# Straight programs instead of loops on four engines of a graph layer with a mixture-of-experts layer behind it

## The chip, the cores and the metric

The kernel runs on one core of a Trainium2 chip. TensorE (PE in the rows) multiplies, VectorE (DVE), ScalarE (ACT) and GpSimd (POOL) do the rest of the arithmetic, SyncE (SP) issues most of the transfers; each engine runs its own instruction stream, and semaphores order them. The metric is the device time of the launch in microseconds (us), lower is better.

## The reference

10,000 nodes with 512 numbers each go through two residual layers. The computation, cut to what matters:

```
x = x + relu(segment_sum(norm * (layernorm(x) @ W.T + b)[row], col))        # 2,500 edges and 10,000 self loops
t = layernorm(x)
p = softmax(t @ gate_w.T); top 4 of 16 experts, softmax of the four values  # weight of each expert per node
x = x + sum_e combine[:, e] * (gelu(t @ re_w1[e] + re_b1[e]) @ re_w2[e] + re_b2[e])
      + mean_j (gelu(t @ se_w1[j] + se_b1[j]) @ se_w2[j] + se_b2[j])        # 2 shared experts
```

All in float32. The kernel splits each float32 operand of a product into a high and a low part and does three passes (high x high, low x high, high x low).

## The kernel before, in words

The first 165 us read the edge lists, sum the edges of each target node into a table in HBM (`edge_sums`), and turn and split the weights. Then the nodes are worked off in G = 20 groups of J = 4 tiles of P = 125 nodes. For a group g the work is:

- SP loads the group into one of XS = 4 buffers `x_tile` (`load`, L318). VectorE takes its statistics (`stats1`, L954), GpSimd works out the scale and bias (`ln1`) and fetches the table's rows (`fetch`, L515), ScalarE normalises into `z_tile` (L642), VectorE adds the edges (`add_edges`, L961).
- The tile is turned without TensorE: VectorE transposes 32x32 blocks into `z_blocks` (`z_turn`, L976), SP moves the blocks to their places with 16 transfers (`move_z`, L334), ScalarE writes the high part (`z_high`, L665), VectorE the low part (`z_rest`, L982).
- TensorE does the graph layer (`gnn`, L1319), VectorE adds it to x (`residual1`, L996) and takes statistics (L1001); GpSimd `ln2`; ScalarE normalises; TensorE transposes (L1300).
- TensorE does the first product of the experts (`ffn1`, L1345); the gate's logits (L709, turned by TensorE in L1325) go through a chain of short VectorE instructions (`gate_probs` and `gate_combine`, L1029 to L1077), each waiting for the one before it, that ends with the weights of the experts, `comb`.
- TensorE turns `comb` (`turn_comb`, L1384), spreads it over the rows of the experts (L1396), VectorE weighs the hidden values (L1013) and splits them (L1018), TensorE does the second product (`ffn2`, L1372), VectorE adds it to x (`residual2`, L1007), SP stores (`store`, L325).

The groups overlap: the body for group g on VectorE does the statistics of group g+2, the gate of g, the graph residual of g+1, then `z_turn` of g+2, and at its end `z_rest` of g+2. The next body starts with `stats1` (L954) and the gate of its group. TensorE's body for g does ffn1 of g, `turn_comb` of g, the graph layer of g+1 and ffn2 of g, in the order written in the program. What orders the engines is the text of the five programs alone; there is no scheduler.

`pipeline` writes such a program: a start, the bodies of groups 0 and 1, then 16 bodies, then the last two. TensorE has its 16 middle bodies written out. VectorE, ScalarE and GpSimd run them as a loop (L269) of four passes with four bodies each; the numbers that semaphore waits compare with, and some addresses, are then kept in registers. The passes of VectorE, ScalarE and GpSimd are groups 2 to 5, 6 to 9, 10 to 13 and 14 to 17. SP has a loop of its own (L371) over groups 0 to 15.

Of the kernel before, what the change touches and what calls it, by code (L numbers as in the profile page):

```python
# [45 lines left out]
def gnn_moe(nc, x, src, dst, gnn_w, gnn_b, gate_w, re_w1, re_b1, re_w2, re_b2, se_w1, se_b1, se_w2, se_b2, out):  # L46
# [9 lines left out]
    G = T // J  # L56
# [11 lines left out]
    XS = 4  # L68
# [8 lines left out]
    with ctx:  # L77
# [177 lines left out]

            return XS * k + u, u % XS, k + u // XS

        def pipeline(eng, first, body, last, unrolled=False):


            first()
            for u in range(2):
                body(0, u)
            if unrolled:
                for k in range((G - 4) // XS):
                    for u in range(2, 2 + XS):
                        body(k, u)
            else:
                with eng.Fori(0, (G - 4) // XS) as k:  # L269
                    for u in range(2, 2 + XS):  # L270
                        body(k, u)
            for u in range(G - 2, G):
                last(0, u)

# [20 lines left out]
        def _(sp):  # L295
# [69 lines left out]
            def body(k, u):  # L365
                move_z(k, u + 2)
                store(k, u)
                load(k, u + XS)

            first()  # L370
            with sp.Fori(0, (G - XS) // XS) as k:  # L371
                for u in range(XS):
                    body(k, u)
            for u in range(G - XS, G - 1):
# [790 lines left out]
        def _(pe):  # L1165
# [138 lines left out]
            def gnn(k, u, j, steady=True):  # L1304
                g, _, _ = steps(k, u)
                pe.wait_ge(zT_lo_ok, J * (g + 1) if steady else J * g + j + 1)
                if steady:
                    if j < 3:
                        pe.wait_ge(act_done, 6 * (g - 1) + 4 + j)
                    else:  # L1310
                        pe.wait_ge(x1_done, J * g + 1)
                elif u == 1:
                    pe.wait_ge(x1_done, J)
                elif j == 3:
                    pe.wait_ge(x1_done, 1)
                n = 0
                for lhs, rhs in passes(zT_hi, zT_lo, wg_hi, wg_lo):
                    for c in range(KC):
                        op = t.matmul(ps[0:P, BANK[5 + j], :], lhs[:, j, c, 0:P], rhs[:, c, :], start=n == 0, stop=n == 3 * KC - 1)  # L1319
                        n += 1  # L1320
                op.then_inc(gnn_done, 1)
# [6 lines left out]
            def ffn1(k, u, m):  # L1328
                g, _, _ = steps(k, u)
                pos = (m + 1) % (MC + 1)  # L1330
                if pos == 0:
                    pe.wait_ge(xT_lo_ok, J * (g + 1))
                    after(pe, out_ready, J * (g - 1) + 1)
                    pe.wait_ge(x1_done, J * (g + 1) + (0 if u else 2))
                elif pos == 1:
                    after(pe, out_ready, J * (g - 1) + 4)
                elif pos >= 3:
                    pe.wait_ge(act_done, 6 * g + pos - 1)
                if m == 1:
                    pe.wait_ge(act_done, 6 * g + 1)  # L1340
                    after(pe, h_lo_ok, 6 * (g - 1) + 2)
                n = 0
                for lhs, rhs in ((w1_hi, xT_hi), (w1_lo, xT_hi), (w1_hi, xT_lo)):
                    for c in range(KC):
                        op = t.matmul(ps[:, BANK[pos], 0:GN], lhs[:, c, m, :], rhs[:, c, :, :].rearrange("p j q -> p (j q)"),  # L1345
                                      start=n == 0, stop=n == 3 * KC - 1)
                        if m == 1 and n == 0:
                            turn_logits()
                        n += 1
                op.then_inc(ffn1_done, 1)  # L1350
# [14 lines left out]
            def ffn2_rest(k, u, j):  # L1365

                g, _, _ = steps(k, u)
                for m in range(MC):
                    if j == 0:
                        pe.wait_ge(h_lo_ok, 6 * g + 3 + m)  # L1370
                    for n, (lhs, rhs) in enumerate(passes(h_hi, h_lo, w2_hi, w2_lo)):
                        op = t.matmul(ps[0:P, BANK[9 + j], :], lhs[:, m, j * P:(j + 1) * P], rhs[:, m, :],  # L1372
                                      start=False, stop=m == MC - 1 and n == 2)
                op.then_inc(ffn2_done, 1)
# [5 lines left out]
            def turn_comb(k, u):  # L1380
                g, _, _ = steps(k, u)
                pe.wait_ge(gated, GATE * (g + 1))
                for j in range(J):
                    op = t.transpose(ps[:, SMALL, j * P:(j + 1) * P], comb[0:P, j, :], ident[0:P, 0:P])  # L1384
                op.then_inc(comb_turned, 1)

            def spread_comb(k, u, m):

                g, _, _ = steps(k, u)
                if m == 0:  # L1390
                    pe.wait_ge(h_lo_ok, 6 * g + 2)
                if m >= 2:
                    pe.wait_ge(weighed, J * g + m - 1)
                else:
                    after(pe, weighed, J * (g - 1) + m + 3)
                t.matmul(ps[:, SPREAD[m % 2], 0:GN], expert_of[:, m, :], h_hi[:, MC, :],  # L1396
                         start=True, stop=True).then_inc(spread, 1)
# [16 lines left out]
            def body(k, u, more=2):  # L1414
                ffn1(k, u, MC)
                ffn1(k, u, 0)
                for m in range(1, MC):
                    ffn1(k, u, m)
                turn_comb(k, u)
                if more and u:  # L1420
                    gnn(k, u + 1, 0)
                spread_comb(k, u, 0)
                spread_comb(k, u, 1)
                if more and u:
                    gnn(k, u + 1, 1)

                early = not more
                if early:
                    ffn2_start(k, u, 0, more)
                spread_comb(k, u, 2)  # L1430
                if early:
                    ffn2_start(k, u, 1, more)
                spread_comb(k, u, 3)
                if more:
                    gnn(k, u + 1, 2)
                    gnn(k, u + 1, 3)
                if early:
                    ffn2_rest(k, u, 0)
                else:
                    ffn2(k, u, 0, more)  # L1440
                if early:
                    ffn2_rest(k, u, 1)
                else:
                    ffn2(k, u, 1, more)
                if more:
                    turn_xn(k, u + 1, 0)
                    turn_xn(k, u + 1, 1)
                ffn2(k, u, 2, more)
                if more:
                    turn_xn(k, u + 1, 2)  # L1450
                    turn_xn(k, u + 1, 3)
                ffn2(k, u, 3, more)

            pipeline(pe, first, body, lambda k, u: body(k, u, more=G - 1 - u), unrolled=True)


_INS = ["x", "src", "dst", "L0_gnn_W", "L0_gnn_b", "L0_ffn_gate_w", "L0_ffn_re_w1", "L0_ffn_re_b1", "L0_ffn_re_w2",
# [20 lines left out]
```

## Time and profile before

| | us |
|---|---|
| median of 3 runs | 1006.54 (1004.63 to 1007.6) |
| the profiled execution | 1009.4 |
| its span, first to last instruction | 1007.7 |
| TensorE busy in the span | 919.6 (91%) |
| VectorE busy | 715.3 (71%) |
| ScalarE busy | 414.3 (41%) |
| GpSimd busy | 364.9 (36%) |

The span is what the trace covers; the launch's own time lies 1.7 us above it in this execution. Times in the rows are counted from the span's start. A row of the timeline names the instruction's start, how long it took, its engine, the line in the program, what it writes and reads, how many instructions stand in it, and in brackets how long the engine sat idle before it and what ended that idle time ("issue": nothing that the profile shows).

### The profile page before, as it was taken

Reading aid. Unit: us, or ns where it says so; the run is one execution under the profiler, and the core shown is the slowest. Engines: PE = TensorE matmul, PEld = TensorE weight load, DVE = VectorE, ACT = ScalarE, POOL = GpSimd, SP = SyncE. Lnnn points to the kernel's source line nnn. Section 1 sums busy time; section 2 is a strip of 40 time slices with the busy share of each in tenths; the row PEclk is TensorE's granted clock in tenths of the full one; section 3 lists DMA queues with packets and bytes.
Section 4 is the critical chain, followed back from the end, with each engine's and each line's share of the span. In section 5 each row is a group of like instructions: output and inputs, shape, how many; then the busy total and the mean of one; then the engine's idle time right before and its main releaser. Section 6 shows DMA issues by size and latency. Waiting matters only on the chain.

```text
span 1007.7 us, 13843 instructions
## 1 busy us (share of the span) xinstructions
PE 919.6 (91%) x4224; PEld 739.7 (73%) x4224; DVE 715.3 (71%) x1603; ACT 414.3 (41%) x697; POOL 364.9 (36%) x705
## 2 busy tenths in 40 slices
PE   4458288999999999989999999999999999999997
PEld 4347166788787787878878777787777888788885
DVE  6867766676967769587686857769676686876644
ACT  3353235353444534436244343434444254353331
POOL 8887745324152241423414243241522414231010
PEclk9578778999999999999999999999999999999999
DMA  6855240143151432505234151331514224132111
GB/s 162 181 149 130 61 113 10 25 109 90 43 133 22 111 77 56 132 4 128 42 92 96 39 131 29 103 91 43 132 22 112 46 86 116 27 81 46 38 42 42
DMA packets 88734, 80.40 MB, mean 80 GB/s; under 512 B 39475, under 2 KB 76339, under 8 KB 83664
## 3 DMA queue, kind: packets, MB, share of 16 engines
q1 hardware_dynamic: 62904, 70.12, 27.3%
q0 software_dynamic: 25760, 9.42, 4.5%
q8 instruction: 34, 0.56, 0.2%
q14 instruction: 36, 0.29, 0.1%
HBM read 55.06 MB, written 25.60 MB: 80 GB/s over the span
## 4 chain that ended last, share of the span: by engine, by line
PE 44%; DVE 23%; SPq 11%; issue 8%; POOL 8%; DMA 5%; ACT 2%; DVEq 0%; POOLq 0%
PE ps L1319 15%; PE ps L1345 12%; SPq L334 11%; PE ps L1372 10%; DMA z_tile<-z_blocks 3%; DVE h_lo L1018 3%; DVE z_blocks L976 3%; DVE zT_lo L982 2%; DVE x_tile L996 2%; DVE st L954 2%; POOL x_tile L428 2%; PE ps L1300 2%; PE ps L1363 2%; DVE hid L1013 2%; PE ps L1396 1%
## 5 line engine op out<-in xcount | busy, mean ns | idle before, releaser
L489 POOL TENSOR_TENSOR sc<-st 125x4 f32<-125x4 f32 x40 | 10.6, 264 | 509.5 <-DVE st L1001 353.3
L1372 PE MATMUL ps<-w_hi,h_hi 128*125 128x512 f32 x320 | 126.3, 395 | 1.1 <-DVE h_lo L1018 1.1
L1372 PE MATMUL ps<-w_lo,h_hi 128*125 128x512 f32 x320 | 126.2, 394 | 0.0
L1372 PE MATMUL ps<-w_hi,h_lo 128*125 128x512 f32 x320 | 125.9, 393 | 0.0
L1007 DVE TENSOR_TENSOR x_tile<-ps,x_tile 125x512 f32<-125x512 f32 x80 | 54.6, 682 | 99.2 <-PE ps L1372 99.2
L515 POOL DMA_INDIRECT u_tile<-edge_sums,row_idx x80 | 103.2, 1290 | 36.3 <-issue 36.3
L651 ACT ACTIVATE xn_tile<-x_tile,sc 125x512 f32<-125x512 f32 x80 | 58.7, 806 | 138.4 <-POOL sc L543 138.4
L1345 PE MATMUL ps<-xT_hi,w_hi 128*128 128x500 f32 x400 | 113.3, 397 | 2.1 <-DVE xT_lo L988 1.4
L1345 PE MATMUL ps<-xT_hi,w_lo 128*128 128x500 f32 x400 | 107.7, 391 | 0.0
L1345 PE MATMUL ps<-xT_lo,w_hi 128*128 128x500 f32 x400 | 107.1, 389 | 0.0
L683 ACT ACTIVATE h_hi<-hid 128x500 fp32r<-128x500 f32 x80 | 48.3, 624 | 127.5 <-DVE hid L1013 127.5
L1319 PE MATMUL ps<-wg_hi,zT_hi 128*125 128x512 f32 x320 | 92.8, 413 | 0.6 <-DVE x_tile L996 0.6
L1319 PE MATMUL ps<-wg_hi,zT_lo 128*125 128x512 f32 x320 | 91.2, 408 | 0.0
L1319 PE MATMUL ps<-wg_lo,zT_hi 128*125 128x512 f32 x320 | 89.5, 402 | 0.0
L1345 PEld LDWEIGHTS ps<-xT_hi,w_hi 128*128 128x128 f32 x400 | 74.1, 189 | 19.1 <-ACT logits_f L709 3.4
L1345 PEld LDWEIGHTS ps<-xT_hi,w_lo 128*128 128x128 f32 x400 | 75.7, 189 | 16.0
L1345 PEld LDWEIGHTS ps<-xT_lo,w_hi 128*128 128x128 f32 x400 | 75.2, 188 | 15.7
L996 DVE SCALAR_TENSOR_TENSOR x_tile<-ps,x_tile 125x512 f32<-125x512 f32 x80 | 54.9, 686 | 33.2 <-PE ps L1319 32.5
L988 DVE TENSOR_TENSOR xT_lo<-ps,xT_hi 128x500 fp32r<-128x500 f32 x80 | 50.6, 674 | 37.1 <-ACT xT_hi L671 34.6
L665 ACT ACTIVATE zT_hi<-z_tile 128x512 fp32r<-128x512 f32 x72 | 39.6, 620 | 85.2 <-DMA z_tile<-z_blocks 85.2
L1319 PEld LDWEIGHTS ps<-wg_hi,zT_lo 128*125 128x125 f32 x320 | 61.5, 192 | 16.7
L1319 PEld LDWEIGHTS ps<-wg_lo,zT_hi 128*125 128x125 f32 x320 | 60.8, 190 | 16.6
(208 smaller groups left out, 1785.4 us busy)
## 6 DMA issues: line engine op xcount, KB each, us to landing
z_tile<-z_blocks SPq DMA_DIRECT2D x288, 64.0 KB
x_tile<-in_x SPq DMA_DIRECT2D x20, 896.0 KB
out<-x_tile SPq DMA_DIRECT2D x19, 896.0 KB
edge_sums<-sums SPq DMA_DIRECT2D x4, 672.0 KB
x_tile<-in_x SPq DMA_DIRECT2D x20, 104.0 KB
out<-x_tile SPq DMA_DIRECT2D x19, 104.0 KB
edge_sums<-sums SPq DMA_DIRECT2D x4, 448.0 KB
u_tile<-edge_sums,row_idx POOLq DMA_INDIRECT x80
```

Of the source, the lines that this page charges most:

```text
L334: sp.dma_start(z_cols[32 * q:32 * (q + 1), :, a, :, :].rearrange("p c j r -> p c (j r)"), z_blocks[32 * a:32 * (a + 1), :, :, :].rearrange ...
L515: gp.indirect_dma_start(u_tile[0:P, j, :], None, table, bass.IndirectOffsetOnAxis(row_idx[0:P, j:j + 1], 0), bounds_check=table_end, oob_i ...
L651: sc.activation(xn_tile[0:P, j, :], x_tile[slot][0:P, j, :], ACT.Identity, bias=sc2[0:P, 11, j:j + 1], scale=sc2[0:P, 9, j:j + 1]).then_in ...
L665: sc.activation(zT_hi[:, :, c, :].rearrange("p j (a r) -> p a j r", r=32), z_cols[:, c, :, :, :], ACT.Copy).then_inc(zT_hi_ok, 1)
L683: sc.activation(h_hi[:, m, :], hid[:, m, :], ACT.Copy).then_inc(h_hi_ok, 1)
L976: v.transpose(z_blocks[:, :, j, :], z_tile[:, j, :].rearrange("p (b f) -> p b f", f=32)).then_inc(z_blocked, 1)
L988: v.tensor_tensor(xT_lo[:, :, j, :], ps[:, TR[j % 2], 0:KC * P].rearrange("p (c q) -> p c q", q=P), f32(xT_hi[:, :, j, :]), ALU.subtract). ...
L996: v.scalar_tensor_tensor(out=x_j, in0=ps[0:P, BANK[5 + j], :], scalar=0.0, in1=x_j, op0=ALU.max, op1=ALU.add).then_inc(x1_done, 1)
L1007: v.tensor_tensor(x_j, ps[0:P, BANK[9 + j], :], x_j, ALU.add).then_inc(out_ready, 1)
L1319: op = t.matmul(ps[0:P, BANK[5 + j], :], lhs[:, j, c, 0:P], rhs[:, c, :], start=n == 0, stop=n == 3 * KC - 1)
L1345: op = t.matmul(ps[:, BANK[pos], 0:GN], lhs[:, c, m, :], rhs[:, c, :, :].rearrange("p j q -> p (j q)"), start=n == 0, stop=n == 3 * KC - 1)
L1372: op = t.matmul(ps[0:P, BANK[9 + j], :], lhs[:, m, j * P:(j + 1) * P], rhs[:, m, :], start=False, stop=m == MC - 1 and n == 2)
```

## The change

The four loops are written out. `pipeline` loses its choice and always writes the 16 middle bodies one behind the other, and SP's `Fori` becomes a Python `range`. No instruction of the arithmetic and no transfer is added, removed or reordered. With constants known, the instructions that worked out semaphore values and addresses in registers are no longer there, nor are the branches.

```diff
-        def pipeline(eng, first, body, last, unrolled=False):
+        def pipeline(eng, first, body, last):
...
-            if unrolled:
-                for k in range((G - 4) // XS):
-                    for u in range(2, 2 + XS):
-                        body(k, u)
-            else:
-                with eng.Fori(0, (G - 4) // XS) as k:
-                    for u in range(2, 2 + XS):
-                        body(k, u)
+            for k in range((G - 4) // XS):
+                for u in range(2, 2 + XS):
+                    body(k, u)
...
             first()
-            with sp.Fori(0, (G - XS) // XS) as k:
+            for k in range((G - XS) // XS):
                 for u in range(XS):
                     body(k, u)
...
-            pipeline(pe, first, body, lambda k, u: body(k, u, more=G - 1 - u), unrolled=True)
+            pipeline(pe, first, body, lambda k, u: body(k, u, more=G - 1 - u))
```

VectorE, the end of the loop before: `z_rest` of the last body of a pass (L982), the counter, and the branch.

```order
526 L1007 TENSOR_TENSOR x_tile<-ps,x_tile 125x512
527 L988 TENSOR_TENSOR xT_lo<-ps,xT_hi 128x4x125 x2
528 L1007 TENSOR_TENSOR x_tile<-ps,x_tile 125x512
529 L982 TENSOR_TENSOR zT_lo<-z_tile,zT_hi 128x4x4x32 x4
530 L269 REGISTER_ALU
531 L269 COMPARE_AND_BRANCH
```

The head of the same loop, to which that branch goes: register instructions (ISA, REGISTER_ALU), the statistics of the next group (L954), the gate's first instruction (L1029).

```order
212 L269 ISA
213 L249 ISA
214 L954 BN_STATS st<-x_tile 125x6 x4
215 L249 ISA
216 L1028 REGISTER_ALU
217 L1029 COPY lg<-ps 125x4x16
```

VectorE in the changed kernel, the same place between group 5 and group 6 (its lines have numbers lower by 5: L977 is `z_rest`, L949 `stats1`, L1024 the gate's first instruction).

```order
417 L1002 TENSOR_TENSOR x_tile<-ps,x_tile 125x512
418 L983 TENSOR_TENSOR xT_lo<-ps,xT_hi 128x4x125 x2
419 L1002 TENSOR_TENSOR x_tile<-ps,x_tile 125x512
420 L977 TENSOR_TENSOR zT_lo<-z_tile,zT_hi 128x4x4x32 x4
421 L949 BN_STATS st<-x_tile 125x6 x4
422 L1024 COPY lg<-ps 125x4x16
423 L1026 TENSOR_REDUCE gs<-lg 125x4
```

The counter, the branch and the register instructions are gone; `stats1` follows `z_rest` in the stream, as it did inside a pass.

SP before, the end of its loop: one store's and one load's transfers with the register instructions for their addresses, the counter, the branch.

```order
80 L325 ISA
81 L325 DMA out<-x_tile 13x2048
82 L318 ISA
83 L318 DMA x_tile<-in_x 112x2048
84 L318 ISA
85 L318 DMA x_tile<-in_x 13x2048
86 L371 REGISTER_ALU
87 L371 COMPARE_AND_BRANCH
```

SP in the changed kernel between two bodies.

```order
66 L320 DMA out<-x_tile 112x2048
67 L320 DMA out<-x_tile 13x2048
68 L313 DMA x_tile<-in_x 112x2048
69 L313 DMA x_tile<-in_x 13x2048
70 L329 DMA z_tile<-z_blocks 32x4x128 x16
```

The transfers and their order are the same; only what worked out their addresses and the branch is left out.

## Rows read from the trace of the kernel before

**Rows 1.** TensorE's waits from 165 us on: us in total, times, longest.

```profile
PE ps L1384 <- DVE comb L1077: 9.2, 11, 2.7
```

**Rows 2.** TensorE's timeline, `turn_comb` of groups 2, 5 to 7, 9, 10, 13 to 15, 17, 19.

```profile
261.45 0.65 PE L1384 MATMUL ps<-ident,comb 125*128 125x125 f32 x4 [0.45 <-DVE comb L1077]
...
388.43 0.65 PE L1384 MATMUL ps<-ident,comb 125*128 125x125 f32 x4 [0.17 <-DVE comb L1077]
433.32 1.09 PE L1384 MATMUL ps<-ident,comb 125*128 125x125 f32 x4 [2.71 <-DVE comb L1077]
476.23 0.59 PE L1384 MATMUL ps<-ident,comb 125*128 125x125 f32 x4
...
560.48 0.65 PE L1384 MATMUL ps<-ident,comb 125*128 125x125 f32 x4
605.08 0.65 PE L1384 MATMUL ps<-ident,comb 125*128 125x125 f32 x4 [2.62 <-DVE comb L1077]
...
732.45 0.65 PE L1384 MATMUL ps<-ident,comb 125*128 125x125 f32 x4 [0.21 <-DVE comb L1077]
776.35 0.65 PE L1384 MATMUL ps<-ident,comb 125*128 125x125 f32 x4 [1.93 <-DVE comb L1077]
819.47 0.65 PE L1384 MATMUL ps<-ident,comb 125*128 125x125 f32 x4
...
902.79 0.59 PE L1384 MATMUL ps<-ident,comb 125*128 125x125 f32 x4
...
985.85 0.59 PE L1384 MATMUL ps<-ident,comb 125*128 125x125 f32 x4
```

**Rows 3.** VectorE's waits from 165 us on: us in total, times, longest.

```profile
DVE st L954 <- issue: 6.8, 3, 2.4
...
DVE gt L1056 <- DVE gs L1053: 1.2, 4, 0.3
DVE gt L1069 <- DVE gt L1066: 0.9, 4, 0.2
```

**Rows 4.** VectorE's timeline around the end of the first pass of its loop.

```profile
419.68 2.50 DVE L982 TENSOR_TENSOR zT_lo<-z_tile,zT_hi 128x512 fp32r<-128x512 f32 x4 [2.54 <-ACT zT_hi L665]
424.38 2.47 DVE L954 BATCH_NORM_STATS2 st<-x_tile 125x6 f32<-125x512 f32 x4 [2.21 <-issue]
```

**Rows 5.** Line L269 (the loop's own instructions), 400 to 440 us: engine, ns, start.

```profile
L269 ACTq COMPARE_BRANCH  x1: 45/45/45, 419.1 to 419.1; - x1
L269 ACTq FUSED_REGOPS  x1: 68/68/68, 419.4 to 419.4; - x1
...
L269 DVEq COMPARE_BRANCH  x1: 63/63/63, 421.3 to 421.3; - x1
L269 DVEq FUSED_REGOPS  x1: 62/62/62, 424.2 to 424.2; - x1
```

**Rows 6.** Busy us by engine around `turn_comb` of group 6; PEclk third from the end.

```profile
432.00:437.00 5.00, 3.67 (x12) 3.09 (x13) 4.46 (x10) 3.67 (x6) 0.00 (x0) 0.66 0.00 0
```

**Rows 7.** VectorE's timeline, statistics to `comb`: group 1 (written out), group 5 (in the loop).

```profile
210.30 2.46 DVE L954 BATCH_NORM_STATS2 st<-x_tile 125x6 f32<-125x512 f32 x4
...
218.59 0.36 DVE L1077 TENSOR_TENSOR comb<-gt,gs 125x192 f32<-125x192 f32 x1
...
379.74 2.46 DVE L954 BATCH_NORM_STATS2 st<-x_tile 125x6 f32<-125x512 f32 x4
...
388.02 0.36 DVE L1077 TENSOR_TENSOR comb<-gt,gs 125x192 f32<-125x192 f32 x1
```

**Rows 8.** Timeline, the moves of z on SP and ScalarE's first use: inside SP's loop, behind it.

```profile
363.26 10.29 SPq L334 DMA_DIRECT2D z_tile<-z_blocks  x16
...
376.66 2.20 ACT L665 ACTIVATE zT_hi<-z_tile 128x512 fp32r<-128x512 f32 x4 [5.05 <-DMA z_tile<-z_blocks]
...
919.51 10.25 SPq L334 DMA_DIRECT2D z_tile<-z_blocks  x16
...
931.34 2.20 ACT L665 ACTIVATE zT_hi<-z_tile 128x512 fp32r<-128x512 f32 x4 [3.47 <-DMA z_tile<-z_blocks]
```

## The prediction

> **What bounds the kernel now.** I read TensorE's waits first. From 165 us on, past the start, its one long wait is for `comb`, the last result of the gate on VectorE: 9.2 us in 11 waits [rows 1]. TensorE's work is otherwise back to back, so the question is what makes `comb` late, and where.
>
> The timeline of `turn_comb`, one start per group, gives the length of a group as the distance of two starts [rows 2]. Three kinds are to be seen.
>
> - From group 17 to 19 two groups take 83.06 us, 41.53 each, with no wait: what TensorE's own work needs.
> - Inside the passes of the loop: groups 2 to 5 take (388.43 - 261.45) / 3 = 42.33 us each, groups 7 to 9 (560.48 - 476.23) / 2 = 42.13, groups 10 to 13 (732.45 - 605.08) / 3 = 42.46. Over these 8 distances 338.60 / 8 = 42.33 us, with waits for `comb` of up to 0.45 us.
> - Into the first group of a new pass (6, 10, 14): 44.89, 44.60 and 43.90 us, with waits of 2.71, 2.62 and 1.93 us, 7.26 of the 9.2.
>
> Why the second kind is above 41.53 is read from the chain through the moves of z. SP issues 16 transfers at 363.26, ScalarE can use them at 376.66 [rows 8], VectorE splits them (four instructions, 2.50 us [rows 4]), takes the statistics at 379.74 and ends `comb` at 388.02 + 0.36 = 388.38 [rows 7], and TensorE starts `turn_comb` at 388.43 [rows 2]. Each step begins as the one before ends, so a group is limited by this chain, about 0.8 us over TensorE's own work. Whatever is put into it on VectorE is paid in full.
>
> VectorE's waits then show what is put in between passes: `stats1` (L954) stands idle three times for "issue", 6.8 us in all, longest 2.4 [rows 3]. The timeline has one: 2.21 us idle after `z_rest`, before 424.38 [rows 4]. The rows of the loop's own line say what it is: VectorE's branch is at 421.3, the first instruction behind it, at the loop's head, at 424.2, 2.9 us later; ScalarE's branch is at 419.1 and its successor at 419.4 [rows 5]. So VectorE's branch back, and only VectorE's, costs nearly 3 us; the last `z_rest` instruction, still running, hides about 0.7 of it, and 2.21 us of idle time are left.
>
> Two pages of the Trainium skill speak of this and disagree. "Runtime: NRT & Kernel Launch", section "Instruction fetch mechanics", says that instructions are read ahead in a straight line and that a taken branch out of the two blocks held must first fetch its target. "Advanced Engine Details and Errata", section "Control Flow Timing", gives a compare-and-branch about 108 ns. By the first the whole VectorE gap goes with the branch and the sum below stands; by the second three branches are worth an estimated 0.3 us. VectorE's branch in this trace agrees with the first, ScalarE's, about 0.3 us, is nearer the second.
>
> **The change part by part.**
>
> *VectorE's three branches back.* I price them by group lengths, since idle time on VectorE is not yet time of the kernel. Without the branch the groups should be like their neighbours, 42.33. The three take 44.89 + 44.60 + 43.90 = 133.39 us, against 3 x 42.33 = 126.99: 6.4 us less. The 6.8 us of idle time on VectorE [rows 3] agree. What is late next is the chain itself, and its 42.33 is already counted.
>
> *TensorE's clock.* Around `turn_comb` of group 6 the mean granted clock is 0.66 over 5 us [rows 6]: part of the stretch at 1.2 GHz, after TensorE had stood 2.71 us; the four transposes take 1.09 us where they otherwise take 0.65 [rows 2]. The lengths that begin there are 476.23 - 433.32 = 42.91 us and, behind the wait of group 14, 819.47 - 776.35 = 43.12, against 42.33: together 1.4 us. With the long waits gone nothing in the middle part leaves TensorE idle for more than 0.5 us, and I take this 1.4 as gained too. Its bounds are 0 (the clock falls anyway) and 1.4.
>
> *Branches of ScalarE, GpSimd and SP.* Priced at nothing. ScalarE's is covered by four instructions of `z_high` (2.20 us [rows 8] against 0.3 [rows 5]). GpSimd's and SP's are not in these rows; bounded by ScalarE's 0.3 and by VectorE's 2.9 each, three times. GpSimd's work before the branch ends in values for a group two bodies later, and SP's next work is the moves, issued when VectorE is done with the blocks. Neither is what TensorE waits for in rows 1. I take 0.
>
> *Register instructions.* Each wait in the loop has one ahead of it. If they cost, the gate, some 17 dependent instructions, would show it. From the start of the statistics to the start of the last gate instruction it is 218.59 - 210.30 = 8.29 us in group 1, which is written out, and 388.02 - 379.74 = 8.28 us in group 5, in the loop [rows 7]. So they run beside the arithmetic: 0.
>
> *The small gaps.* In the loop the gate has a gap of 0.2 to 0.3 us four times at L1056 and four times at L1069, 1.2 + 0.9 = 2.1 us [rows 3]: once a pass each, so they belong to a place in the program and not to its data. In a program of another length such places fall elsewhere. Between none (2.1 us gained) and one in each of the 16 groups (16 x 0.26 = 4.2, so 2.1 lost) I take 0.2 gained, since a part of each is slack.
>
> *SP's moves.* The same 16 transfers with the same constant addresses. First issue to first use is 376.66 - 363.26 = 13.4 us in the loop and 931.34 - 919.51 = 11.8 us behind it [rows 8], where no fetch of table rows runs beside it. So the distance follows the traffic, and that stays. 0, bounds below in the rivals.
>
> Sum: 6.4 + 1.4 + 0.2 = 8.0 us. On the profiled execution, 1009.4, that is 1001.4 us. The median of the runs, 1006.54, lies 2.9 below it, and the measured time is such a median: 998.5 us, 0.8% less.
>
> **The rivals.**
>
> *A. The chain comes under TensorE's own work.* If freeing four engines of their registers shortened the chain by 0.8 us a group, every group from 2 to 17 would take 41.53: (902.79 - 261.45) - 15 x 41.53 = 18.4 us less, 988 us. For it: the last groups do run so [rows 2]. Against it: the gate takes the same time in both forms [rows 7]. Half of it would be 993.
>
> *B. The gap is not the branch.* If fetching the program costs VectorE the same in a straight stream, the stalls of nearly 3 us turn up elsewhere and the time stays near 1006. For it: the written-out stream must be fetched too, and is longer than the loop's. Against it: `stats1` waits for "issue" three times only [rows 3], all at branches, though groups 0, 1, 18 and 19 are written out on VectorE already. The second of the two rules above would also end here: branches worth 0.3 us, 1006.2, by an estimate; a trace of this branch speaks against it.
>
> *C. Half of it.* The 6.8 us go, but the chain meets the next late thing, ScalarE's part or the moves, in the group behind, and the clock falls in other places: 3.5 to 5 us gained, 1002.
>
> *D. Slower: the moves of z and the fetch meet worse.* GpSimd's and SP's streams change, so the fetch of table rows can start some tenths earlier and lie more fully on the moves. The price is read from the two distances above, 13.4 with the fetch beside and 11.8 without: another 1.6 us in each of 16 groups would be 25.6, less 8.0: 1024 us. From 0.5 us per group on it turns the sign. Against it: both start from VectorE's instructions, whose distance the change leaves.
>
> **How the numbers follow.** The forecast has 0.73, with a range of its own of 996 to 1001; A 0.08, B 0.07, C 0.08, D 0.04. What can be told from no change is about 0.3%, 3 us: faster means under 1003.5. The forecast and A are faster, and about seven in eight of C: 0.88. B and the rest of C are the same: 0.08. D is slower: 0.04. The range reaches up over C and down half way into A: 994 to 1003.
>
> **What would show it.** In the changed kernel `stats1` has no idle time for "issue", and the line of the loop has no rows. TensorE's waits for `comb` fall from 9.2 to about 2.5 us, none over 0.7. The lengths into groups 6, 10 and 14 are 42 to 42.8 us, and the granted clock stays at 1.00 from 200 us to 990. The gate's length from statistics to `comb` stays 8.3 to 8.6, with gaps of 0.2 to 0.3 at changing lines. The moves keep their 13.4 us to first use. It is wrong if gaps of 2 us turn up inside the straight streams (B), if the groups fall to 41.53 (A), or if the moves take over 13.9 us (D).

## The result and the profile after

The changed kernel takes 993.42 us (median of 4 runs, 993.09 to 994.24), the kernel before beside it 1006.01 (4 runs, 1004.63 to 1007.6): ratio 0.9876, 95% interval 0.9858 to 0.9893, 12.6 us less. It is faster as forecast, but by more than the 8.0 us of the sum, and below the range of 994 to 1003. The profiled execution took 993.45 us (span 991.7), against 1009.4 before: 16.0 us. The two accounts differ since the profiled execution of before was longer than any of the four beside it.

The line numbers of the changed kernel are 5 lower. TensorE's waits from 165 us on (in total, times, longest), those of its matmuls and then those of its weight loads:

```profile
PE ps L1379 <- DVE comb L1072: 0.2, 1, 0.2
...
PEld ps L1379 <- DVE comb L1072: 2.7, 6, 0.6
```

The 9.2 us in 11 waits [rows 1] are 0.2 us in one; those of the weight loads were 14.4 us in 13 before. The starts of `turn_comb` that answer to [rows 2], of groups 2, 5 to 7, 9, 10, 13 to 15 and 17:

```profile
261.11 0.65 PE L1379 MATMUL ps<-ident,comb 125*128 125x125 f32 x4
...
386.48 0.65 PE L1379 MATMUL ps<-ident,comb 125*128 125x125 f32 x4
428.25 0.59 PE L1379 MATMUL ps<-ident,comb 125*128 125x125 f32 x4
469.94 0.59 PE L1379 MATMUL ps<-ident,comb 125*128 125x125 f32 x4
...
553.43 0.59 PE L1379 MATMUL ps<-ident,comb 125*128 125x125 f32 x4
595.01 0.59 PE L1379 MATMUL ps<-ident,comb 125*128 125x125 f32 x4
...
720.49 0.65 PE L1379 MATMUL ps<-ident,comb 125*128 125x125 f32 x4 [0.19 <-DVE comb L1072]
762.23 0.59 PE L1379 MATMUL ps<-ident,comb 125*128 125x125 f32 x4
803.81 0.59 PE L1379 MATMUL ps<-ident,comb 125*128 125x125 f32 x4
...
886.84 0.59 PE L1379 MATMUL ps<-ident,comb 125*128 125x125 f32 x4
```

Into groups 6, 10 and 14 it is now 41.77, 41.58 and 41.74 us. The distances that were 42.33 are (386.48 - 261.11) / 3 = 41.79, (553.43 - 469.94) / 2 = 41.75 and (720.49 - 595.01) / 3 = 41.83. They fell too, and this is what the sum did not have. At the place of [rows 4], VectorE's timeline has no idle time between `z_rest` and `stats1`:

```profile
417.04 2.50 DVE L977 TENSOR_TENSOR zT_lo<-z_tile,zT_hi 128x512 fp32r<-128x512 f32 x4 [1.96 <-ACT zT_hi L660]
419.46 2.46 DVE L949 BATCH_NORM_STATS2 st<-x_tile 125x6 f32<-125x512 f32 x4
```

Its waits for the rest of the middle part hold one row for "issue", at another line; those of [rows 3] are gone, the small gaps in the gate too. The row that is left stood in before as well, with 2.5 us in 7:

```profile
DVE xT_lo L983 <- issue: 3.6, 10, 0.4
```

The line of the loop [rows 5] has no rows left. TensorE is busy all through the two windows around `turn_comb` of group 6 (the columns of [rows 6]), at full clock:

```profile
427.00:432.00 5.00, 5.00 (x25) 3.85 (x24) 4.61 (x10) 3.50 (x6) 0.00 (x0) 1.00 0.00 0
432.00:437.00 5.00, 5.00 (x23) 3.94 (x22) 4.08 (x7) 1.21 (x2) 0.00 (x0) 1.00 0.01 3
```

The gate of group 5 [rows 7] takes 386.07 - 377.77 = 8.30 us from the first statistics to the last instruction, where it took 8.28:

```profile
377.77 2.46 DVE L949 BATCH_NORM_STATS2 st<-x_tile 125x6 f32<-125x512 f32 x4
...
386.07 0.36 DVE L1072 TENSOR_TENSOR comb<-gt,gs 125x192 f32<-125x192 f32 x1
```

And the moves that end just ahead of group 5's gate [rows 8] are used for the first time 374.69 - 361.67 = 13.0 us after their first issue, where it was 13.4. (They carry z of group 6, but what they hold up is the gate of group 5, and I call them the moves of group 5 here and below.)

```profile
361.67 10.27 SPq L329 DMA_DIRECT2D z_tile<-z_blocks  x16
...
374.69 2.20 ACT L660 ACTIVATE zT_hi<-z_tile 128x512 fp32r<-128x512 f32 x4 [4.67 <-DMA z_tile<-z_blocks]
```

The page sums it up in the row of the chain that ended last. Of before, then of after:

```profile
PE 44%; DVE 23%; SPq 11%; issue 8%; POOL 8%; DMA 5%; ACT 2%; DVEq 0%; POOLq 0%
```

```profile
PE 70%; DVE 12%; POOL 5%; issue 4%; SPq 4%; DMA 3%; ACT 1%; POOLq 0%; DVEq 0%
```

TensorE's own work is now most of what sets the time.

**Where the 16.0 us of the two profiled executions are.** All of it lies in the lengths into groups 2 to 17: 683.5 us before, 667.6 after.

| lengths | before | after | less | counted in the forecast |
|---|---|---|---|---|
| into 6, 10, 14 (a branch) | 133.39 | 125.09 | 8.3 | 6.4 |
| into 7 and 15 (clock low after the stall) | 86.03 | 83.27 | 2.8 | 1.4 |
| the other eleven | 464.10 | 459.20 | 4.9 | 0.2 |

The last row holds for this pair of executions only. Two more profiles of the changed kernel were taken later, e13 and e17 below, and of the three, after has the shortest groups. Against the same profile of before they give 7.8 and 8.0 us in the first row, 2.7 and 2.6 in the second, but 2.9 and 1.3 in the third.

### The profile page after: what moved, and what is told of

Read it like the earlier page. It is cut to its first block, busy times and chain, and to the rows that moved or that the text cites. A ratio compares the mean times of both kernels' runs of the same rounds, so it can differ in the third digit from the quotient of the medians.

```text
span 991.7 us, 12587 instructions
## 1 busy us (share of the span) xinstructions
PE 912.0 (92%) x4224; PEld 737.5 (74%) x4224; DVE 716.2 (72%) x1603; ACT 414.6 (42%) x697; POOL 364.0 (37%) x705
## 4 chain that ended last, share of the span: by engine, by line
PE 70%; DVE 12%; POOL 5%; issue 4%; SPq 4%; DMA 3%; ACT 1%; POOLq 0%; DVEq 0%
PE ps L1340 22%; PE ps L1314 19%; PE ps L1367 18%; SPq L329 4%; PE ps L1295 3%; PE ps L1358 3%; PE ps L1391 2%; PE ps L1236 1%; DMA z_tile<-z_blocks 1%; DVE h_lo L1013 1%; DVE z_blocks L971 1%; DVE zT_lo L977 1%; DMA x_tile<-in_x,node_u 1%; DVE x_tile L991 1%; PE ps L1379 1%
## 5 line engine op out<-in xcount | busy, mean ns | idle before, releaser
L983 DVE TENSOR_TENSOR xT_lo<-ps,xT_hi 128x500 fp32r<-128x500 f32 x80 | 50.6, 674 | 37.3 <-ACT xT_hi L666 33.7
```

What stands on the lines that cost most here:

```text
L983: v.tensor_tensor(xT_lo[:, :, j, :], ps[:, TR[j % 2], 0:KC * P].rearrange("p (c q) -> p c q", q=P), f32(xT_hi[:, :, j, :]), ALU.subtract). ...
```

## The experiments

Medians of one kernel differ between comparisons: the changed kernel took 993.4 us in the first, 996.65 and 996.13 in two later ones on other chips, where before took 1006.0, 1007.1 and 1006.3. So I compare times within a comparison, and the gain of the whole change is 12.6, 10.5 or 10.2 us. Before's runs scatter by about ±4 us, those of the changed kernel by ±0.5 to ±1.6. Ratios are against before on the same chip, with their 95% interval.

### Which engine: one written out, or all but one (first chip, before 1007.31)

Theory: the gain is VectorE's branches. Rival: it comes from the streams of the others too.

`e1_dve_only`: only VectorE written out.

```diff
-            pipeline(dve, first, body, lambda k, u: body(k, u, more=G - 1 - u))
+            pipeline(dve, first, body, lambda k, u: body(k, u, more=G - 1 - u), unrolled=True)
```

> VectorE written out, the other three keep their loops. Theory 1 (all of the gain is VectorE's three branches back and what follows from them): about 993.5 us, ratio to before 0.988. Theory 2 (the part beyond my 8 us comes from SP's or GpSimd's straight program, by which the moves of z arrive about 0.4 us earlier): 998 us, and first issue to first use of the moves keeps its 13.5 us.

`e2_not_dve`: the other engines written out, VectorE with its loop.

> ScalarE, GpSimd and SP written out, VectorE keeps its loop. Theory 1: the time of before, 1006, with three idle times of 2.2 us at the statistics. Theory 2: 1001 to 1002, the three idle times still there and the moves of z at 13.1 us from first issue to first use.

`e3_not_sp`: all but SP. `e4_sp_only`: SP alone.

```diff
-                with sp.Fori(0, (G - 4) // XS) as k:
+                for k in range((G - 4) // XS):
```

> All written out but SP, which keeps its loop. Theory 1: 993.5. Theory 2, in the form that SP's loop slows its own transfers: 998, moves at 13.5 us.

> SP alone written out. Theory 1: 1006. Theory 2 with SP as the cause: 1001 to 1002, moves at 13.1 us.

| kernel | median us | ratio | interval |
|---|---|---|---|
| e1_dve_only | 996.01 | 0.9882 | 0.9861 to 0.9904 |
| e2_not_dve | 1007.66 | 1.0007 | 0.9990 to 1.0024 |
| e3_not_sp | 994.21 | 0.9865 | 0.9843 to 0.9886 |
| e4_sp_only | 1008.56 | 1.0015 | 0.9996 to 1.0033 |

VectorE alone gives 11.3 us, the others together without it nothing (0.3 us more, inside the interval), SP alone nothing. The changed kernel itself was not run here. e1's time lies between the 993.5 and the 998 of its two theories, and e3, with ScalarE and GpSimd written out as well, takes 1.8 us less than e1, with no overlap of their runs. Part of that is scatter that has nothing to do with loops: the length into group 1 is 40.41 us in e1's profile and 38.87 in e3's, and one kernel shows both values (38.84 in e9, 40.36 in e16). Whether something is left for ScalarE or GpSimd is not shown here. The trace of e1 has no idle time at `stats1` and none of the small gaps; its waits for `comb` are short. In e2 all three rows of VectorE are as before:

```profile
PE ps L1384 <- DVE comb L1077: 1.2, 7, 0.2
```

```profile
PE ps L1384 <- DVE comb L1077: 8.8, 8, 2.5
...
DVE st L954 <- issue: 6.5, 3, 2.2
...
DVE gt L1056 <- DVE gs L1053: 1.2, 4, 0.3
DVE gt L1069 <- DVE gt L1066: 0.9, 4, 0.2
```

So both the stalls and the small gaps belong to VectorE's loop, whatever the others do.

### Is it the time that VectorE stands, or something else of the loop? (second chip, before 1006.47)

`e5_stall_back`: the changed kernel with work put where the branches stalled: four spare statistics instructions, 2.4 us of VectorE, ahead of `stats1` in groups 6, 10 and 14. Their results are not used. `e8_one_more`: one such instruction in each of groups 2 to 17, 9.8 us in all.

```diff
+                if XS * k + u in (6, 10, 14):
+                    for n in range(4):
+                        v.bn_stats(spare[0:P, (XS * k + u) * 4 + n, :], f32(w2_lo[0:P, n % MC, :]))
```

```diff
+                if 2 <= XS * k + u < G - 2:
+                    for n in range(1):
```

> The changed kernel with four spare statistics instructions (4 x 0.61 us) on VectorE ahead of the statistics of groups 6, 10 and 14, where the branches back stood. Theory 1 (the branches act as 2.2 to 2.4 us of idle time on VectorE, and TensorE's clock falls behind the waits they cause): 7.0 us for the three and 1.5 to 2.7 for the clock, 1001.5 to 1003, lengths into these groups of 44.1. Theory 3 (VectorE's loop costs in other ways that this does not bring back): still 3 to 5 us under before's 1007. If TensorE's own work were the bound, 994 to 995.

> The changed kernel with one spare statistics instruction (0.61 us) on VectorE ahead of the statistics in each of groups 2 to 17. If the chain through the moves of z and TensorE's own work are now nearly level (41.7 against 41.5): each group pays 0.61 less a slack of 0.1 to 0.3, together 6 to 8 us, 1000 to 1001. If TensorE's work alone is the bound: 994. If the chain still is, in full: 1003.

`e6_dve_two_passes`: VectorE's loop has two passes of eight groups, so one branch back instead of three; all other engines are written out. `e7_act_two_passes`: the same with ScalarE's loop alone.

```diff
-                with eng.Fori(0, (G - 4) // XS) as k:
-                    for u in range(2, 2 + XS):
-                        body(k, u)
+                with eng.Fori(0, (G - 4) // (2 * XS)) as k:
+                    for u in range(2, 2 + 2 * XS):
+                        body(k * 2, u)
```

> All written out but VectorE, whose 16 bodies run as two passes of eight instead of four of four: one branch back, at group 10. Theory 1: one third of what the three cost, 993.4 + 2.3 + about 1 = 996 to 997. If the loop's registers or its small gaps in the gate were what costs, they are all still there and the time is 1000 or more.

> All written out but ScalarE, with two passes of eight bodies; its pass is then about 450 instructions long in place of 227, as VectorE's 439 in the kernel before. If the length of the pass decides whether a branch back stalls, ScalarE's branch now takes about 2.9 us instead of 0.3, and since z_high covers 2.1 of it, it shows 0.8 of idle time at the logits; the kernel: 993.5 to 995. If ScalarE's branches are cheap whatever the length: 0.3 us again.

| kernel | median us | ratio | interval |
|---|---|---|---|
| e5_stall_back | 1005.66 | 0.9987 | 0.9971 to 1.0003 |
| e8_one_more | 1004.68 | 0.9987 | 0.9974 to 1.0001 |
| e6_dve_two_passes | 998.93 | 0.9928 | 0.9903 to 0.9952 |
| e7_act_two_passes | 999.59 | 0.9928 | 0.9902 to 0.9953 |

With no loop at all, three stalls made by arithmetic bring the time back almost to before's. The changed kernel itself was run on this chip only later:

`e17_after_third` (the changed kernel) and `e18_stall_again` (the kernel of e5), before 1006.3.

> The changed kernel beside the next run on one chip: 993.4 to 996.7, by the chip.

> The three stalls of 2.44 us put back (7.3 us on VectorE in three places), beside the changed kernel. Spread over twelve places the same 7.3 us cost 5.7 us on one chip. If long waits cost more than short ones (TensorE's clock falls behind them): 9 to 12 us over the changed kernel. If not: 6.5 to 7.

They took 996.13 (ratio 0.9896, 0.9881 to 0.9911) and 1005.06 us (0.9986, 0.9973 to 1.0000). The stalls cost 8.9 us of the 10.2 us between before and after. That is between the two sums of the expectation (6.5 to 7, and 9 to 12). The four expectations above start from 993.4 us. Counted from 996.13, on the same chip but in another comparison, e5 (9.5 us) is as its theory 1 said, e6 too (2.8 against 3.3), and e8 (8.55) lies between its first sum of 6 to 8 and the 9.8 of a chain that pays in full. e7 is not: it was to cost 1.6 at most and cost 3.5. VectorE's timeline of e18 shows the stall made of work (L1115), and TensorE's its result, a wait like that of [rows 2]:

```profile
417.96 2.50 DVE L978 TENSOR_TENSOR zT_lo<-z_tile,zT_hi 128x512 fp32r<-128x512 f32 x4 [1.97 <-ACT zT_hi L661]
420.37 2.46 DVE L1115 BATCH_NORM_STATS2 spare<-w_lo 125x6 f32<-125x512 f32 x4
422.76 2.45 DVE L950 BATCH_NORM_STATS2 st<-x_tile 125x6 f32<-125x512 f32 x4
```

```profile
431.44 0.65 PE L1383 MATMUL ps<-ident,comb 125*128 125x125 f32 x4 [2.12 <-DVE comb L1073]
...
601.43 1.09 PE L1383 MATMUL ps<-ident,comb 125*128 125x125 f32 x4 [2.55 <-DVE comb L1073]
```

The clock behind them is not the same: after the wait of group 6 the transposes take 0.65 us, after that of group 10 1.09, and the window there has a granted clock of 0.72 (PEclk third from the end), that is a stretch at 1.2 GHz:

```profile
600.00:606.00 6.00, 4.57 (x16) 3.78 (x17) 4.53 (x11) 3.76 (x7) 0.00 (x0) 0.72 0.00 0
```

The length into group 11 is 43.39 us in e18, 41.60 in the profile of after. So the clock term is real, and comes with the stall, not with the loop. Against e17's profile the lengths into 6, 10 and 14 are 7.1 us longer and the one into 11 1.7 us, together 8.8, which is what the medians say.

In e6 one branch leaves one stall and half of the small gaps; it is 2.8 us over e17 (another comparison, same chip):

```profile
DVE st L954 <- issue: 2.2, 1, 2.2
DVE gt L1056 <- DVE gs L1053: 0.6, 2, 0.3
DVE gt L1069 <- DVE gt L1066: 0.5, 2, 0.2
```

The gaps at the two lines, four each with three branches and two each with one, count the entries into the pass: they stand in the first groups behind each entry. e7 shows a branch of ScalarE that costs what VectorE's does, 3.5 us over e17. Its loop's rows (engine, ns, start), then its timeline behind the branch:

```profile
L269 ACTq COMPARE_BRANCH  x2: 40/45/50, 582.9 to 920.7; - x2
L269 ACTq FUSED_REGOPS  x2: 78/80/83, 248.5 to 587.6; - x2
```

```profile
582.81 2.19 ACT L665 ACTIVATE zT_hi<-z_tile 128x512 fp32r<-128x512 f32 x4 [4.97 <-DMA z_tile<-z_blocks]
587.81 0.59 ACT L709 ACTIVATE logits_f<-ps 128x500 f32<-128x500 f32 x1 [2.80 <-issue]
...
593.82 0.68 ACT L678 ACTIVATE hid<-ps,b 128x500 f32<-128x500 f32 x1 [3.56 <-issue]
```

The branch at 582.9 is followed by its target's first instruction at 587.6, 4.7 us later, and by a second stall of 3.56 us six us on. Part of the cost is the clock here too: 0.67 granted over the 2.5 us from 587.

The trace's single packets show a fetch of the program inside the stall. In before, a packet of 8 KB on q14, one of the two queues of kind instruction, starts at 422.36, 1.0 us behind VectorE's branch at 421.33 and 1.8 us ahead of the loop's head at 424.15; the same stands behind the other two branches (594.13 and 765.41), behind e6's (587.70) and behind ScalarE's in e7 (586.10). Between a branch of ScalarE in before and its target, 0.3 us later, there is none. In the changed kernel there is none from 393 to 466 us. The packets do not name the engine that they are for, so that it waits for them is read from the times alone.

In before, ScalarE's pass has 227 instructions by the trace's count, and its branch took 0.3 us [rows 5]; here the pass has about 450. VectorE's pass with a 2.9 us branch has 439, SP's 118 and GpSimd's 216, at 0.2 to 0.3 us each. The stall therefore goes with the length of the pass that is jumped back over, not with the engine alone. It is not in proportion to it: VectorE's pass in e6 has 872 instructions, and its branch takes 2.85 us (586.66 to 589.51), as over 439. Where between 227 and 439 it sets in was not tried, nor a short pass on VectorE. Why ScalarE's branch took 4.7 us stays open.

### GpSimd, ScalarE, and the fetch of table rows (third chip, before 1006.68)

`e9_not_pool` and `e10_not_act`: the changed kernel with one engine's loop left, ratios 0.9904 (0.9885 to 0.9923, 996.72 us) and 0.9892 (0.9871 to 0.9914, 995.67 us).

> All written out but GpSimd, which keeps its loop. VectorE alone written out gave 996.0, all four 993.4. Theory 4 (the rest is GpSimd's: its straight program starts the fetch of table rows up to 0.5 us earlier, and the moves of z, which lie beside it, end some tenths earlier): 995 to 996, and the moves' distance from first issue to first use is 13.4 us over the groups with a fetch, as with GpSimd looping before. If GpSimd has no part in it: 993.4 and 13.1.

> All written out but ScalarE, with its loop of four bodies, whose branch back takes 0.3 us. Theory 4: 993.5, within noise of all written out. If ScalarE's registers and branches are the rest: 995 to 996.

e9 was slower than I had thought, and e10 too. The changed kernel hadn't been run on that chip, so on the next one (before 1007.12) it ran beside the same kernel again: `e13_after_again` 996.65 us (0.9890, 0.9872 to 0.9907), `e16_not_pool_again` 996.83 us (0.9891, 0.9873 to 0.9909).

> The changed kernel again, on the same chip as the three below: 993.4 if nothing depends on the chip.

> All written out but GpSimd, again, beside the changed kernel on the same chip. If GpSimd's loop costs what the first run showed: 3 us over the changed kernel. If that was the chip: under 1 us.

GpSimd's loop costs nothing that this pair shows (0.2 us). The 3 us lie between the comparisons, not between the kernels.

`e11_after_no_fetch` and `e12_before_no_fetch` leave out the fetch of the table rows for groups 2 to 19, so what the edges would add there is missing: the moves of z have SP's queue and the DMA engines to themselves.

```diff
-                fetch(k, u + 2)
...
-                dve.wait_ge(u_in, 64 * (g + 1))
+                dve.wait_ge(u_zeroed, g + 1)
+                if u < 2:
+                    dve.wait_ge(u_in, 64 * (g + 1))
```

> The changed kernel without the fetch of table rows for groups 2 to 19 (their edges are left out of the result). If the fetch is what holds the moves of z up: their distance falls from 13.1 to 11.8 us, every group takes TensorE's own 41.5, and the time is 990 to 991. If the moves are as long without it: 993.4.

> The kernel before without the same fetches. If the floor of TensorE's own work decides how much of a stall is paid: with the moves 1.3 us shorter each branch's 2.3 us costs only what is over a slack of about 1 us, the neighbours take 41.5 and not 42.3, and the time is 993 to 997, against 1006. If stalls are paid in full whatever the slack: 990.5 + 8 = 998.5 or more.

e11 took 991.51 us (0.9850, 0.9830 to 0.9870), e12 1002.38 us (0.9953, 0.9933 to 0.9972). Without the fetch beside them the moves of group 5 in e11 are used 11.75 us after their first issue, and all groups from 2 to 17 take 41.57 us on average, TensorE's own 41.53. Not all moves are that short: in about every second group their issue alone takes 10.7 to 11.7 us, fetch or not. What the missing fetch shortens is the landing behind the last issue, 1.5 us in all groups of e11 but one:

```profile
361.31 10.26 SPq L329 DMA_DIRECT2D z_tile<-z_blocks  x16
...
373.06 2.20 ACT L659 ACTIVATE zT_hi<-z_tile 128x512 fp32r<-128x512 f32 x4 [3.40 <-DMA z_tile<-z_blocks]
```

That is the floor of this stage, and it shows what the 42.33 was: TensorE's 41.53 and up to 0.8 us from the moves beside the fetch. In e12, where all four loops run, the groups inside the passes that follow no stall take 41.5 to 41.8 us as well. e12 missed what I expected of it (993 to 997). I had thought that with 0.8 us of slack in each group the stalls would be hidden in part. They were paid nearly in full: lengths into 6, 10 and 14 of 44.33, 43.60 and 43.79 us, 7.2 in all over e11, and longer stalls,

```profile
DVE st L953 <- issue: 7.9, 3, 3.2
```

The medians are 10.9 us apart. The rest is the clock: the lengths into 11 and 15 are 43.55 and 43.16 us, 3.7 over e11 together, with a granted clock of 0.66 over the 5 us from 597.5 and 0.53 over the 2.5 us from 770.

### Spread out instead of in one piece, and an earlier fetch (fourth chip, with e13)

`e14_spread`: the 7.3 us of spare statistics of e5, as one instruction in each of groups 2 to 13. `e15_early_fetch`: GpSimd issues the fetch half a body earlier, ahead of the moves.

```diff
+                if 2 <= XS * k + u < 14:
+                    for n in range(1):
+                        v.bn_stats(spare[0:P, (XS * k + u) * 4 + n, :], f32(w2_lo[0:P, n % MC, :]))
```

```diff
                 fetch(0, 1)
+                rows_for(0, 2)
+                fetch(0, 2)
...
                 ln1(k, u + 2)
-                rows_for(k, u + 2)
-                fetch(k, u + 2)
+                if XS * k + u + 3 < G:
+                    rows_for(k, u + 3)
+                    fetch(k, u + 3)
                 ln2(k, u + 1)
```

> Twelve spare statistics instructions as in the run that put the stalls back (7.3 us of VectorE), but one each ahead of the statistics of groups 2 to 13 in place of four each at three groups. No wait of TensorE over 1 us, so if long waits and the fall of its clock behind them are part of what the branches cost, this costs 0.7 us a group, 8.5 us: 1001.5 to 1002, against 1005.7 for the three stalls. If a microsecond on VectorE costs the same wherever it stands: 1005 to 1006.

> The changed kernel with the fetch of table rows moved ahead by half a body on GpSimd, so that it ends before the moves of z start. If the fetch beside the moves is what is left over TensorE's own work: the moves take 11.8 us, the groups 41.5, and the time is that without the fetch, 991.5. If the early fetch delays something else (ln2, the loads): 993.4 or more.

e14 took 1002.30 us (0.9942, 0.9923 to 0.9961): 5.65 us over e13, 0.77 us per us of work put in. The expected time came about by luck: it was 8.5 us over a start of 993.4. The three stalls of e18 cost 8.9 us for the same 7.3, 1.22 per us, and e8's sixteen 8.55 for 9.8 (0.87). In e14 no wait for `comb` is above 0.8 us, and the granted clock is 1.00 from 200 us on:

```profile
PE ps L1383 <- DVE comb L1073: 5.9, 10, 0.8
```

So a stall in one piece costs more per us than the same time in small pieces. The profiles divide it: in e18 the three lengths with the stall take 7.1 us more than in e17, nearly all of the 7.3, and the clock adds 1.7. That the small pieces cost less than their length because they fall partly into slack is an argument only. The two pairs ran on different chips.

e15 took 996.46 us (0.9886, 0.9869 to 0.9904), e13's time. Its middle part is at the floor: the moves of group 5 take 11.7 us again,

```profile
366.52 10.25 SPq L329 DMA_DIRECT2D z_tile<-z_blocks  x16
...
378.26 2.20 ACT L663 ACTIVATE zT_hi<-z_tile 128x512 fp32r<-128x512 f32 x4 [3.36 <-DMA z_tile<-z_blocks]
```

and the fifteen lengths from the start of group 2 to that of 17 are 890.22 - 266.58 = 623.64 us, where e13 has 890.50 - 262.40 = 628.10. `turn_comb` of groups 2 and 17, of e15 and then of e13:

```profile
266.58 0.59 PE L1382 MATMUL ps<-ident,comb 125*128 125x125 f32 x4
...
890.22 0.59 PE L1382 MATMUL ps<-ident,comb 125*128 125x125 f32 x4
```

```profile
262.40 0.65 PE L1379 MATMUL ps<-ident,comb 125*128 125x125 f32 x4 [0.20 <-DVE comb L1072]
...
890.50 0.59 PE L1379 MATMUL ps<-ident,comb 125*128 125x125 f32 x4
```

It gains 4.5 us there and starts 4.2 us later, because at the start GpSimd's `ln2` of group 0 now stands behind one more fetch and begins at 156.3 us instead of 151.0. A form that leaves the start as it was would have been the next to try; it was not tried, and no kernel of this study is shown to beat the changed one.

## Why the prediction was right and where it was wrong

**The bound.** Right. TensorE waited for `comb`, its waits went from 9.2 us to 0.2 (0.8 and 0.9 in e13 and e17), and the lengths of the groups account for all of the difference.

**VectorE's three branches.** The mechanism was right: e1 and e2 give at least nearly all of the gain to VectorE, e18 takes most of it away again without a branch, e6 about a quarter with a single one. Idle time at `stats1` and the loop's rows went as said. The size was too small: 8.3 us instead of 6.4 (7.8 and 8.0 with e13 and e17). The step that failed is "without the branch the groups should be like their neighbours, 42.33". The 42.33 was read from an execution 3 us above the median, and from groups that the moves beside the fetch held up; the 41.53 of TensorE's own work stood beside it as the floor. In the changed kernel groups 6, 10 and 14 take 41.7 us in after and 41.8 in e17. Over 41.7, 133.39 us are 8.3 more. Pricing by the floor would have given 133.39 - 3 x 41.53 = 8.8 for this term, 3.0 for the next and 11.8 for both, where the medians gained 12.6, 10.5 and 10.2.

**TensorE's clock.** Right in kind, and small by the same step: 1.4 us against 42.33 as the base, 2.8 us measured (2.7 and 2.6 with e13 and e17). Group 7 adds to it: its moves are short in every trace of the full kernel (11.89 us before, 11.73 after, where its neighbours have 13 to 13.9), so its undisturbed length is 41.7, not 42.33. The granted clock was 1.00 from 200 us on, as said.

**Small gaps.** Wrong. I priced them at 0.2 us, as a thing of the place in a long program that would fall elsewhere. Groups with a gap took 8.8 to 8.9 us from the statistics to the end of `comb`, all sixteen take 8.65 now: 1.7 us of VectorE in all, of which 0.8 stands in groups 6, 10 and 14. e6 shows why: the gaps come with each entry into a pass, four times with three branches, twice with one. They belong to the loop, and the straight stream has none of them at these lines. The gaps of up to 0.4 us that it does have at L983 (3.6 us in 10) are of another kind: before has them too, and e11, e12 and e15, where no fetch of table rows lies beside the moves, have none. Their eight groups are 2, 3, 6, 7, 10, 11, 14 and 15, so they are spread over the three rows of the table.

**SP's moves.** Priced at 0 and said to keep their 13.4 us. Right within the scatter. In the eleven groups without a branch or a low clock they took 13.37 us on average from first issue to first use before, and 13.01 after, which looks like most of the eleven lengths' 4.9 us. But in e17, the changed kernel again, they take 13.37, in e13 13.18, and in e2, which has before's time and VectorE's loop, 13.14. So neither the 0.36 us nor most of the 4.9 is shown to come from the change. Without group 11, whose clock is low in e2 and e4, the ten lengths left are 42.20, 41.92 and 42.11 us on average in before, e2 and e4, where VectorE loops, and 41.76, 41.96 and 42.11 in after, e13 and e17. What shortens the moves from one execution to the next stays open. It is not the issue alone: in group 5 that took 10.29 us [rows 8] and takes 10.27, and the landing behind it 3.1 us and now 2.8. e11 (1.5 us) and e15 show only that this landing grows with the fetch of table rows beside it.

**Second wait.** Not in the sum at all. When TensorE's weight load for `turn_comb` has to wait for `comb`, a later weight load waits for `h_hi` (14 times, 7.8 us in before, 13 times, 6.5 us in after, from 165 us on), and the part from `turn_comb` to the last of the four instructions of `residual1` takes 13.1 to 13.2 us instead of 12.9. Without that first wait the part is 12.9 to 13.0. Over the eleven lengths this part is 1.4 us shorter after than before, in this pair of executions.

**Branches of the others, register instructions.** Right, as far as the runs can tell: e2 and e4 cannot be told from before, nor e16 from e13; e3 (994.21, against 996.01 of e1 on its chip) and e10 lie where the changed kernel lies in other comparisons. The 1.8 us between e1 and e3 stay open. And group 5's gate takes 8.30 us in a straight stream and took 8.28 in the loop.

**The rivals.** A, the groups at TensorE's own 41.53, came about in good part in the profile of after, 41.72 us on average, and by half in e13 and e17, 41.88 and 41.98. Its cause was another one than I gave: not the registers (e1 leaves three engines with theirs, and e12, with all of them, has groups at 41.5), but the stalls, the clock and the gaps of VectorE's loop. The range ended half way to A at 994, and the measured time fell just beyond. The 996.65 and 996.13 us of the later comparisons lie inside it, but the gain there, 10.5 and 10.2 us, is still above the 8.0 us of the sum. B is refuted: no gap of 2 us turned up on VectorE in the straight stream. The program is fetched there too, in about as many packets, 36 on that queue before, 30 after, but VectorE has no idle time over 0.4 us there that the profile gives to "issue":

```profile
q14 instruction: 36, 0.29, 0.1%
```

```profile
q14 instruction: 30, 0.25, 0.1%
```

C did not happen: no later thing took the gain back. D did not happen, moves and fetch meet as before.

**The page rules.** That instructions are read ahead in a straight line and a taken branch back must first fetch its target (the Trainium skill, "Runtime: NRT & Kernel Launch", section "Instruction fetch mechanics") agrees with VectorE's branch here and with ScalarE's of 4.7 us in e7, where the pass is long: a packet of the program's queue starts between branch and target each time. The 108 ns of "Advanced Engine Details and Errata", section "Control Flow Timing", in the same skill, is near only to what short passes show (0.2 to 0.3 us here).

## What to carry to other kernels

Look for the target's first instruction behind the branch row of a loop on the engine that feeds the bound: if it comes microseconds later, write the loop out on that engine, and leave the others as they are. (That a shorter pass would do as well is suggested by the engines with short ones; it was not tried.) Price such a stall by what the groups take where nothing is in the way (the floor seen at the end of the program), not by the disturbed neighbours: they have delays of their own, and here taking them as the base hid some 3 us of the gain. And count the clock with it: a stall in one piece that leaves the bound engine idle for 2 us cost 1.2 us per us, the same time in twelve pieces 0.8.

## What the runs showed of the hardware

- A taken branch back cost 0.2 to 0.3 us over passes of 118 to 227 instructions, 2.8 to 3.1 us on VectorE over 439 in before (once 3.8 in e12), 2.85 over 872 (e6), and 4.7 us on ScalarE over some 450, where a second stall of 3.56 us followed (e7). A packet of 8 KB on q14, a queue of kind instruction, starts inside each of the long ones, and in none of ScalarE's short ones.
- Small gaps of 0.2 to 0.3 us stand in the gate in the first two groups behind each entry into a pass on VectorE and in no others (before, e2, e6), and not in a straight stream.
- TensorE's clock fell to 1.2 GHz behind some of the waits of 1.9 to 2.7 us and not behind others of the same length: behind 2 of 3 in before and e12, 1 of 3 in e18, not behind the one in e6. It did not fall in e14, whose waits are 0.8 us at most.
- From the end of the last issue of the moves of z to their first use it is 1.5 us with no fetch beside them (e11, group 5: 373.06 - 361.31 - 10.26, and all but one of its other groups), and 3.1 us in before and 2.8 in after at the same place with it.
- The changed kernel differs by about 3 us between comparisons (993.4, 996.65, 996.13), where before differs by 1 us. A difference of 0.3% needs both kernels in one comparison.
